# Two graph layers on one core: narrow first row sets, VectorE transposes for the wide ones, and a fifth PSUM bank in pass three

## What was changed

The first 1024 rows are handled as four sets of 256 rows, the other 3072 as six sets of 512. A chunk of a narrow set holds 256 rows by 8 source tiles, so that four chunks make a set; it is stored in the order in which it lands, and the readers address it through `block_of` and `row_of`. x is therefore split for pass one in full during the first set, in six units. `HELD_AT` is written anew by chunk number, with blocks (group, set). Narrow sets 1 and 3 use bank 5 for their small products. In wide sets the turn of x1 moves from TensorE and ScalarE to VectorE, as sixteen transposes of 32 x 32 blocks. The scale of the pass-two operand is made apart from that of x, after chunk 5. The last quarter of x is loaded in two pieces, the two first-layer weights in one load from SyncE. Pass three rotates over five banks.

```diff
+SETS = (2, 2, 2, 2, 4, 4, 4, 4, 4, 4)
+STEPS = ("sums", "std", "norm", "turn", "copy", "small", "split", "self", "copy_rt")
+STEPS_AT = [dict(zip(STEPS, (0, 1, 1, 1, 2, 2, 3, 4, 7)))] + [dict(zip(STEPS, (0, 0, 1, 1, 2, 2, 3, 4, 7)))] * (
+    NARROW_SETS - 1) + [dict(zip(STEPS, (0, 1, 1, 1, 2, 2, 3, 4, 7)))] * (len(SETS) - NARROW_SETS)
 HELD_AT = {
-    (1, 5): ((0, 0),), (1, 6): ((1, 0),),
-    (2, 1): ((2, 0),), (2, 4): ((0, 1),), (2, 5): ((1, 1),),
...
+    8: ((0, 0),),
+    12: ((0, 1),), 13: ((1, 0), (1, 1)),
+    16: ((0, 2), (1, 2)), 20: ((0, 3), (1, 3)),
+    24: ((2, 0), (2, 1), (2, 2), (2, 3)), 26: ((3, 0), (3, 1)),
+    32: ((0, 4), (1, 4)), 34: ((2, 4),),
+    40: ((3, 2), (3, 3), (3, 4)), 42: ((0, 5),),
+    48: ((1, 5), (2, 5)), 50: ((3, 5),),
+    56: ((4, 0), (4, 1), (4, 2), (4, 3)), 58: ((4, 4),),
 }
+X_UNITS = ((0, 4), (4, 8), (8, 16), (16, 24), (24, 28), (28, 32))
+X_LOADS = ((0, 8), (8, 16), (16, 24), (24, 28), (28, 32))
+READY_TO_SMALL = 6
...
-        P3_BANKS = (5, 6, 7, 0)
+        P3_BANKS = (5, 6, 7, 0, 3)
...
+        def small_bank(u):
+            return 5 if u in (1, 3) else MA
...
+        def block_of(g, j, t):
+            if g < NARROW_GROUPS:
+                half, lo = t // 2, t % 2 * P
+                return narrow(g)[:, half, j, lo:lo + P]
+            return a8[:, g, j, t * P:(t + 1) * P]
+
+        def row_of(g, j):
+            return narrow(g)[:, :, j, :] if g < NARROW_GROUPS else a8[:, g, j, :]
...
-                pool.dma_start(a8[:, g, c * GT:(c + 1) * GT, :], adj_t[n].rearrange("p (t i) -> p t i", t=GT)
+                pool.dma_start(chunk_bytes[:, n, :], adj_narrow[n] if n < SPLIT_CHUNKS else adj_t[n]
                                ).then_inc(adj_in[n % FLIGHT], 16)
...
+            def turn_blocks(u):
+                dve.wait_ge(x1_ready, u + 1)
+                dve.wait_ge(rt_done, u)
+                into = turned[:].rearrange("p (t i) -> p t i", t=GT)
+                for a in range(0, P, BLOCK):
+                    for b in range(0, P, BLOCK):
+                        ins = nc.vector.transpose(into[b:b + BLOCK, 0:SETS[u], a:a + BLOCK],
+                                                  rows[a:a + BLOCK, set_tiles(u), b:b + BLOCK])
+                ins.then_inc(x1t_ready, 1)
...
-            for b in ready[:4]:
+            for b in ready[:READY_TO_SMALL]:
                 pass2_block(*b)
-            turn_x1(GROUPS - 1)
-            for b in ready[4:6]:
+            neighbour_product0(LAST_SET)
+            for b in ready[READY_TO_SMALL:]:
                 pass2_block(*b)
-            neighbour_product0(GROUPS - 1)
```

More of the change, by code:

```diff
@@ L73, with set_chunk, set_of, group_sets @@
 EXP_ONE = 1 << 23
+def set_chunk(u):
+    return PER_TILE * SET_FIRST[u]
+def set_of(n):
+    return max(u for u in range(len(SETS)) if set_chunk(u) <= n)
+def group_sets(g):
+    return [u for u in range(len(SETS)) if SET_FIRST[u] // GT == g]
+def sources(n):
+    u = set_of(n)
+    width = CW // (SETS[u] * P)
+    c = n - set_chunk(u)
+    return range(c * width, (c + 1) * width)
+def steps_at(n, step):
+    return [u for u in range(LAST_SET) if set_chunk(u + 1) + STEPS_AT[u][step] == n]
 def held_schedule():
     done = [b for blocks in HELD_AT.values() for b in blocks]
-    for (s, c), blocks in HELD_AT.items():
-        for g, j in blocks:
-            assert g < HELD and (g < s or (g == s and j < c)) and (j < s - 1 or (j == s - 1 and c > C_SPLIT))
+    for n, blocks in HELD_AT.items():
+        for g, v in blocks:
+            assert g < HELD and n > set_chunk(v + 1) + STEPS_AT[v]["split"]
+            for u in group_sets(g):
+                landed = [j for m in range(set_chunk(u), min(n, set_chunk(u) + PER_TILE * SETS[u])) for j in sources(m)]
+                assert all(j in landed for j in range(SET_FIRST[v], SET_FIRST[v] + SETS[v]))
     assert len(done) == len(set(done))
-    return HELD_AT, [(g, j) for j in range(GROUPS) for g in range(HELD) if (g, j) not in done]
-def graph_layers(nc, x, adj_t, wn0, wn0_t, ws0_t, w1_t, x1_dram, out):
+    return HELD_AT, [(g, v) for v in range(len(SETS)) for g in range(HELD) if (g, v) not in done]
+def graph_layers(nc, x, adj_narrow, adj_t, wn0, w0_t, w1_t, x1_dram, out):
     held_at, held_rest = held_schedule()
@@ L150, in graph_layers, with narrow, set_tiles, set_cols @@
             "p (t d) -> p t d", t=TILES)
+        chunk_bytes = a8[:].rearrange("p g t i -> p (g t i)").rearrange("p (n c) -> p n c", n=NCHUNK)
+        def narrow(g):
+            return a8[:, g, :, :].rearrange("p t i -> p (t i)").rearrange("p (h j i) -> p h j i", h=2, j=TILES)
+        def block_of(g, j, t):
[5 more added lines that the diff above has]
+            return narrow(g)[:, :, j, :] if g < NARROW_GROUPS else a8[:, g, j, :]
+        def set_tiles(u):
+            return slice(SET_FIRST[u], SET_FIRST[u] + SETS[u])
+        def set_cols(u):
+            return slice(0, SETS[u] * P)
         seen = stage[:, STAGED - 1, :].bitcast(U32)
@@ L155, in apart @@
         def apart(n):
-            space = turned[:, 2 * D:4 * D] if n == 1 else hidden[:, 0:2 * D] if n == 2 else turned[:, 0:2 * D]
-            return space.rearrange("p (k i) -> p k i", k=2)
-        x_in = [sem(f"x_in{q}") for q in range(4)]
+            return (turned[:, 2 * D:3 * D], turned[:, 3 * D:4 * D], hidden[:, 0:D], turned[:, 0:D], turned[:, D:2 * D])[n - 1]
+        x_in = [sem(f"x_in{q}") for q in range(len(X_LOADS))]
         wn0_in = sem("wn0_in")
-        w_in = sem("w_in")
+        w0_in = sem("w0_in")
         w1_in = sem("w1_in")
@@ L181, in graph_layers @@
         x1t_ready = sem("x1t_ready")
-        x1_stored = sem("x1_stored")
+        x1_stored = [sem(f"x1_stored{k}") for k in range(2)]
         g0_done = sem("g0_done")
@@ L250, in _ @@
         def _(sp):
-            q = TILES // 4
-            for k in range(4):
-                sp.dma_start(rows[:, k * q:(k + 1) * q, :], x_nodes[:, k * q:(k + 1) * q, :]).then_inc(x_in[k], 16)
+            for k, (first, end) in enumerate(X_LOADS):
+                sp.dma_start(rows[:, first:end, :], x_nodes[:, first:end, :]).then_inc(x_in[k], 16)
+            wait_landed(sp, W0_AFTER)
+            sp.dma_start(w0t_sb[:], w0_t).then_inc(w0_in, 16)
             half = TILES // 2
@@ L257, in _ @@
                 sp.wait_ge(g1_lo, GROUPS // 2 * (h + 1))
-                sp.wait_ge(x1_stored, 16 * GROUPS)
+                for k in range(2):
+                    sp.wait_ge(x1_stored[k], 16 * (len(SETS) // 2))
                 sp.dma_start(g1[:, h * half:(h + 1) * half, :], x1_nodes[:, h * half:(h + 1) * half, :]
@@ L313, in _, with group_std @@
             nc.scalar.activation(bound[:, 1:2], peaks[:, 15:16], ACT.Sqrt, scale=float(D)).then_inc(bound_ready, 1)
[L315 to L317 removed]
+            def group_std(u):
+                act.wait_ge(var_ready, u + 1)
                 act.wait_ge(eps_ready, 1)
[L319 to L327, removed]
@@ L329, in split_g0, with copy_x1t @@
-            def split_g0(s):
-                act.wait_ge(g0_done, s + 1)
-                nc.scalar.activation(gparts[:, s * GT:(s + 1) * GT, 0:D], ps[:, MA, :].rearrange("p (t d) -> p t d", t=GT),
+                nc.scalar.activation(std2[:, 0:SETS[u]], mv[:, 0:SETS[u], 1], ACT.Sqrt, bias=eps4_sx, scale=4.0
+                                     ).then_inc(std_ready, 1)
+            def copy_x1t(u):
+                if u < TURNED_BY_PE:
+                    act.wait_ge(x1_turned, u + 1)
+                    nc.scalar.activation(turned[:, set_cols(u)], ps[:, small_bank(u), set_cols(u)], ACT.Copy
+                                         ).then_inc(x1t_ready, 1)
+                act.wait_ge(x1_ready, u + 1)
+                act.dma_start(x1_nodes[:, set_tiles(u), :], rows[:, set_tiles(u), :]).then_inc(x1_stored[u % 2], 16)
@@ L333, in split_g0, with copy_rt @@
+            def split_g0(u):
+                act.wait_ge(g0_done, u + 1)
+                act.wait_ge(scale_ready, 2)
+                nc.scalar.activation(gparts[:, set_tiles(u), 0:D], ps[:, small_bank(u), set_cols(u)].rearrange("p (t d) -> p t d", t=SETS[u]),
                                      ACT.Copy, scale=scale[:, 1:2]).then_inc(g0_hi, 1)
[L335 to L339, removed]
+            def copy_rt(u):
+                act.wait_ge(rt_done, u + 1)
+                act.wait_ge(x1_stored[u % 2], 16 * (u // 2 + 1))
+                nc.scalar.activation(rows[:, set_tiles(u), :].rearrange("p t d -> p (t d)"), ps[:, small_bank(u), set_cols(u)],
@@ L340, in copy_rt, with split_x @@
                                      ACT.Copy).then_inc(rt_copied, 1)
-            def split_x(c):
-                nc.scalar.activation(xparts[:, c * GT:(c + 1) * GT, 0:D], rows[:, c * GT:(c + 1) * GT, :],
-                                     ACT.Copy, scale=scale[:, 0:1]).then_inc(x_hi, 1)
+            def split_x(k):
+                tiles = slice(*X_UNITS[k])
```

(219 more changed lines are left out.)

99 lines of the change are left out of this document (53 added, 46 removed), and 5 rows, old and new, of the table HELD_AT.

## What the kernel has to compute

```python
def layer(h, w_self, w_neigh):
    return relu(h @ w_self.T + (A @ h) @ w_neigh.T)      # A is adj as float

x = layernorm(x + x + A @ x)                             # pass one, x1
x = layernorm(x + layer(layer(x, ws0, wn0), ws1, wn1))   # pass two, pass three
```

## Where the time went without the edit

| what | before |
|---|---|
| median of 3 runs | 395.22 us |
| the profiled execution's own time | 395.36 us |
| its span | 393.4 us |
| PE, DVE, ACT busy | 371.2, 196.6, 50.5 us |
| granted TensorE clock, mean | 0.998 |
| DMA queue of the adjacency, 16.78 MB | 42.5% of 16 engines' span |
| chain by engine | PE 87%, DMA 10%, DVE 1% |

### One profiled run, no edit

The page is one execution under the profiler, slowest core; times in us unless marked ns, Lnnn a source line. Parts: engine busy times, 40 slices in busy tenths (PEclk is TensorE's granted clock), DMA queues, the critical chain, the costliest instruction groups (busy, mean ns, idle before and its releaser), DMA issues.

```text
span 393.4 us, 6627 instructions
## 1 busy us (share of the span) xinstructions
PE 371.2 (94%) x2776; PEld 277.7 (71%) x2776; DVE 196.6 (50%) x630; ACT 50.5 (13%) x109; POOL 34.9 (9%) x72
## 2 busy tenths in 40 slices
PE   0597999999999999999999999999999999999994
PEld 0386677776686676778745665455888888888884
DVE  4704031220400404113094546936369999999975
ACT  3500101010010010101001310015101000001000
POOL 3122121222221222100000000000000000000000
PEclk9999999999999999999999999999999999999999
DMA  7999999999999999950000000002030000000001
GB/s 230 110 110 108 127 107 126 107 116 118 107 127 115 108 126 108 121 59 28 2 27 0 1 2 0 2 0 100 8 108 29 4 24 29 27 2 29 27 29 31
DMA packets 13424, 25.95 MB, mean 66 GB/s; under 512 B 1488, under 2 KB 2512, under 8 KB 13136
## 3 DMA queue, kind: packets, MB, share of 16 engines
q0 software_dynamic: 9216, 16.78, 42.5%
q1 hardware_dynamic: 2448, 6.29, 4.5%
q10 hardware_dynamic: 1728, 2.43, 1.9%
HBM read 71.63 MB, written 4.19 MB: 193 GB/s over the span
## 4 chain that ended last, share of the span: by engine, by line
PE 87%; DMA 10%; DVE 1%; issue 0%; SPq 0%; ACT 0%
PE ps L488 28%; PE ps L556 27%; PE ps L451 23%; DMA a<-in_adj_t 9%; PE ps L505 4%; PE ps L479 2%; PE ps L472 2%; DMA rows<-in_x 1%; PE ps L463 1%; PE ps L578 1%; DVE rows L846 0%; PE ps L436 0%; DVE rows L841 0%; SPq L253 0%; DVE rows L869 0%
## 5 line engine op out<-in xcount | busy, mean ns | idle before, releaser
L451 PE MATMUL ps<-xparts,a 128*128 128x256 f16 x1024 | 121.5, 276 | 5.5 <-DVE xparts L670 2.8
L451 PEld LDWEIGHTS ps<-xparts,a 128*128 128x128 fp8e4 x1024 | 100.7, 99 | 26.9 <-DMA a<-in_adj_t 3.5
L488 PE MATMUL ps<-a,gparts 128*128 128x512 fp8e4 x512 | 116.4, 379 | 0.0
L556 PE MATMUL ps<-stage,a 128*128 128x256 f16 x992 | 109.1, 273 | 0.3 <-DVE rows L846 0.3
L556 PEld LDWEIGHTS ps<-stage,a 128*128 128x128 fp8e4 x992 | 97.0, 98 | 12.1 <-DVE rows L846 0.6
L488 PEld LDWEIGHTS ps<-a,gparts 128*128 128x128 f16 x512 | 50.0, 98 | 56.4 <-issue 2.9
L677 DVE SCALAR_TENSOR_TENSOR rows<-rows,cols,ps 128x512 f32<-128x512 f32 x8 | 6.0, 748 | 92.2 <-PE ps L451 92.2
L846 DVE SCALAR_TENSOR_TENSOR rows<-ps,inv,rows 128x128 f32<-128x128 f32 x124 | 43.1, 348 | 7.7 <-PE ps L556 7.3
L303 POOL DMA_DIRECT2D a<-in_adj_t x64 | 34.1, 533 | 127.7 <-DMA a<-in_adj_t 122.6
L663 DVE TENSOR_TENSOR stage<-stage,a 128x2048 uint32<-128x2048 uint32 x14 | 31.9, 2278 | 0.2
L712 DVE SCALAR_TENSOR_TENSOR gparts<-ps,scale,gparts 128x512 f16<-128x512 f32 x8 | 6.0, 751 | 46.2 <-ACT gparts L332 46.2
(11 more groups left out here) (69 smaller groups left out, 191.9 us busy)
## 6 DMA issues: line engine op xcount, KB each, us to landing
a<-in_adj_t POOLq DMA_DIRECT2D x64, 256.0 KB, 10.0
rows<-in_x SPq DMA_DIRECT2D x4, 512.0 KB, 5.8
x_dram<-rows ACTq DMA_DIRECT2D x8, 256.0 KB, 7.4
xparts<-x_dram SPq DMA_DIRECT2D x2, 1024.0 KB, 5.0
out<-rows SPq DMA_DIRECT2D x7, 256.0 KB, 2.0
out<-rows SPq DMA_DIRECT2D x4, 64.0 KB, 2.1
w1t_sb<-in_w_t ACTq DMA_DIRECT2D x1, 128.0 KB, 6.8
turned<-in_wn ACTq DMA_DIRECT2D x1, 64.0 KB, 4.7
```

What stands on the lines that cost most here:

```text
L451: mm = pe.matmul(sums1(s)[:, t, :], a8[:, s, j, t * P:(t + 1) * P], xparts[:, j, :], start=(j == 0 and t % 2 == 0), stop=(j == TILES - 1), ...
L488: mm = pe.matmul(ps[:, acc_bank(g), :], gparts[:, j, part * D:(part + 1) * D], a8[:, g, j, :], start=(first and j == jg * GT and part == 0 ...
L556: mm = pe.matmul(ps[:, P3_BANKS[t % 4], part * 2 * D:(part + 1) * 2 * D], a8[:, t // GT, j, (t % GT) * P:(t % GT + 1) * P], g1parts[:, j, ...
```

## Forecast, written ahead of the run

Adjacency loads were taken to bound the kernel until 43.27 us, then TensorE to the end of pass three. Sum: 395.2 - 2.3 - 2.7 - 0.3 + 0.5 = 390.4 us, between 388.6 and 393.0 us.

## Timing with the edit

The edit saved 0.9% of the run time.

The changed kernel takes 391.66 us (391.59 to 392.04, 6 runs) against 395.17 us (394.7 to 396.69, 6 runs) before: ratio 0.991, 95% interval 0.990 to 0.9919. It is 3.5 us faster, inside the predicted range and 1.3 us above the predicted time.

A forecast was written before the change was run, and what follows sets the result against it.

The forecast's parts named there:

- That TensorE idles between chunks until about 43 us and that narrow sets fill it: Pass one: TensorE idles about 0.8 us a chunk; small products and half blocks fit in, putting it 2.3 us ahead.
- That part of the lead is given back by waiting for chunks: TensorE, running closer behind the loads, may now await chunks: 0.5 us set against the gain.
- That TensorE's six turns of 0.44 us go: TensorE's turn of a group, 0.44 us, goes for six wide sets: 2.7 us saved.
- That VectorE's turning is hidden: Wide sets: 5.1 us normalization plus sixteen transposes of about 0.2 us make 8.3 us; neighbour product wanted after 10.4 us.
- The fifth bank: Pass three: the wait for a bank, 0.3 us, should go.
- The way to a slower kernel: Block transposes take 0.5 us, VectorE's chain 13.1 us, TensorE waits 2.7 us in six wide sets: about 406 us.

## Afterwards

### Why the prediction was right in sign and 1.3 us too low

The main cause of the 3.5 us gained is twofold, in roughly equal parts. Work of TensorE moved into time in which it waited for loads: with 512-row sets in place of the 256-row sets (TensorE turning in both) the kernel took 394.72 us against 393.23 us, 1.5 us, or 1.3 us when each is set against the kernel before as run beside it; with two half blocks of pass two taken out of the early idle time alone it took 393.37 us against 391.66 us. And work of TensorE went to VectorE: with TensorE turning the wide sets the kernel took 393.23 us, 1.6 us more. The fifth PSUM bank of pass three gave the rest, 0.6 us in the run without it (392.26 us).

- **That TensorE idles between chunks until about 43 us and that narrow sets fill it** was right, the size a little high. The forecast was a lead of 2.3 us after 14 chunks. Its own figures (49.1 against 49.52 us, and one block of 1.73 us more) give 2.15 us, and the traces show 2.0 us (chunk 13, counted from zero, ends at 49.07 and 49.36 us, with half blocks worth one more whole block done).
- **That part of the lead is given back by waiting for chunks** was right: 0.5 us forecast, 0.65 us found as the remainder of the balance of the two traces, 0.54 us of it as a wait for one chunk, with the loads on the chain until 71.41 us. The lead is not all given back.
- **That TensorE's six turns of 0.44 us go** was right: 2.65 us. They are absent from the chain.
- **That VectorE's turning is hidden** failed. The estimate was 0.2 us a block transpose, from other small operations of VectorE; it is 0.303 us by itself and 0.316 us from one to the next. VectorE's chain, normalizing and turning, became 5.1 + 5.05 = 10.2 us and not 8.3 us, against 10.4 us until TensorE starts the neighbour product, whose weights are the turned rows. That leaves no time for the first weight load to run ahead of the product: 1.4 us of waits in six sets, and 1.1 us on the chain, as the neighbour product shows 1.06 us and not 0.89 us. With the neighbour product, its split and the self product one chunk later in the wide sets the kernel took 390.63 us, 1.0 us under the changed kernel, and the product was back at 0.89 us: that is the missing term, in size and place. The whole miss of 1.3 us is about this 1.1 us, 0.3 us of lead and 0.15 us of waits, less 0.16 to 0.3 us that the fifth bank gave beyond its forecast. That the 390.63 us come within 0.3 us of the predicted 390.4 us is so in part luck, as these smaller errors cancel in part. The Trainium skill, TensorE: Matmul & The Clock Gate, in Part 2, has weight loads pulled ahead of matmuls in flight; the trace of that run agrees, as the product's weight load begins at 106.23 us under matmuls that end at about 106.5 us.
- **The fifth bank**, forecast at 0.3 us by the one row in which matmuls waited for a bank, gave 0.46 us between the traces and 0.6 us in its run. That row was too small a measure: the weight load ahead of the same matmul waited 0.6 us. What makes up the difference is not shown further.
- **The way to a slower kernel** that was named, block transposes of 0.5 us, did not come; at 0.316 us VectorE's chain still ended 0.2 us before the product was due. The run with 512-row sets, the blocks of pass two at their old places between the chunks, and VectorE turning shows how little room that is: 398.83 us, 3.7 us slower than the kernel before. There the last set had seven blocks of pass two to cover VectorE and not sixteen, TensorE waited 2.4 us for VectorE's split of the product, and worked at a granted clock of 0.54 for the next 3.5 us; in the set before, it waited 1.6 us for the turn.

The Trainium skill, VectorE: DVE Perf Modes, in Rules for kernel authors, sends a 128 x 128 transpose to TensorE where PSUM will do. TensorE is indeed the faster at it here, 0.44 us for a set against 5.05 us, eleven times as long. But TensorE is the chain from 71 us on and VectorE is busy for only 59% of the span, and so moving the turns to VectorE still made the kernel 1.6 us faster: in this kernel the measurement decides against that rule. The same page, in The three transpose paths, has VectorE transpose 32 x 32 blocks independently; here a set takes sixteen instructions, one for each place of a block, 96 in the trace.

### What to carry to other kernels

Where an engine waits for loads at first and is the limit later, ask what becomes possible earlier if the first units of work are smaller. Two half blocks of 1.73 us together, taken out of the wait and put behind the last one, cost 1.7 us here; but a lead can be lost in part to later waits, as 2.0 us became about 1.3 us here. When work is moved to an idle engine, compare its whole chain with the moment at which the busy engine wants the result, with a measured duration or a generous one, and leave time for the weight load ahead of the first matmul: 0.1 us per instruction, sixteen times, was the difference here between hidden and 1.1 us lost. Places in a schedule that were tuned for one latency may not carry over to another: with 512-row sets and the old places the same move of the turns made the kernel 4.1 us slower (398.83 against 394.72 us), and here 1.6 us faster.

### What the runs showed of the hardware

- A VectorE transpose over 32 partitions and 128 float32 elements each, which is four blocks of 32 x 32, took 303 ns, and sixteen in a row 5.05 us.
- In front of the neighbour product, eight float32 matmuls of 128 x 128, TensorE's weight load has a semaphore wait on VectorE's turn. Where the turn had ended 1.6 us before the weight load began, the product took 0.89 us of the chain; where the weight load had to wait (0.18 us in a middle set, 0.46 us in the last), it took 1.06 to 1.12 us.
- After a stretch from 210 to 212 us in which TensorE was busy for 0.07 us, its granted clock was 0.5 from 213 to 216 us, the 1.2 GHz level, while matmuls ran without a gap, and back at 1.0 from 217 us. Two float32 matmuls of 128 x 512 took 1.83 us there and 0.86 us elsewhere. This is in the windows of the run with wide sets and VectorE's turning:

```profile
210.00:212.00 2.00, 0.07 (x1) 0.00 (x0) 2.00 (x2) 0.00 (x0) 0.00 (x0) 1.00 0.00 0
...
213.00:214.00 1.00, 1.00 (x2) 0.15 (x1) 0.00 (x0) 0.00 (x0) 0.00 (x0) 0.50 0.00 0
...
217.00:218.00 1.00, 1.00 (x7) 0.44 (x5) 0.92 (x2) 0.14 (x1) 0.00 (x0) 1.00 0.00 0
```
